# One routing table's matmul operand in another layout, written ahead of the table of superblock sizes

### Which function is being tuned?

```python
xn = layernorm(x)                                    # x: (2, 1024, 512), 2048 tokens
attn = einsum('bes,st->bet', xn, Wr + Wc) + bias     # decay matrices, a scan along each row
probs = softmax(xn.reshape(-1, 512) @ gate_w)        # 8 experts
topk_w, topk_idx = top_k(probs, 2); topk_w /= topk_w.sum(-1)
# for each (token, choice) pair, sorted by expert:
h = silu(rows @ w1[e]) * (rows @ w3[e])              # 512 -> 1792
y = h @ w2[e]                                        # 1792 -> 512
out = x + attn + sum over the two choices of topk_w * y
```

### What was edited?

The operand `pick_rest` has the pair number (32 of them) as its outermost index instead of its innermost, so the 140 columns that one product reads lie side by side. VectorE's multiplication still runs over parts, tiles and pairs in the old order, with the pairs innermost, and so writes neighbouring elements 140 elements apart. The two instructions that make the operand now stand ahead of the eight that work out the size of each superblock.

```diff
-        pick_rest = place("pick_rest", [P, 2, REST, NKT], BF16, x_at)
+        pick_rest = place("pick_rest", [P, NKT, 2, REST], BF16, x_at)
...
+            chain(dve.tensor_tensor(rest_hot[:, :, :], tile_const[:, FIRST:NTAB, :], by_tile(tile_b[:, :], REST),
+                                    ALU.is_equal))
+            in_tiles(pick_rest.rearrange("p k a n -> p a n k"), rest_hot, REST).then_inc(rest_ready, 1)
             chain(dve.tensor_scalar(Q[2][:, :, :], Q[1][:, :, :], 0.0, None, ALU.is_gt))
             for _, less in SIZES[:-1]:
                 chain(dve.scalar_tensor_tensor(Q[2][:, :, :], Q[1][:, :, :], float(less), Q[2][:, :, :],
...
             dve.tensor_copy(tab[:, :, :], tab_f[:, :, :]).then_inc(tab_ready, 1)
-            chain(dve.tensor_tensor(rest_hot[:, :, :], tile_const[:, FIRST:NTAB, :], by_tile(tile_b[:, :], REST),
-                                    ALU.is_equal))
-            in_tiles(pick_rest, rest_hot, REST).then_inc(rest_ready, 1)
             for h in range(2):
                 lo13(0, 0, 0, h)
...
                     last = pe.matmul(rest_ps.rearrange("p (a n) -> p a n", a=2), pick_lane[:, :, kt],
-                                     pick_rest[:, :, :, kt], start=(kt == 0), stop=(kt == NKT - 1))
+                                     pick_rest[:, kt, :, :], start=(kt == 0), stop=(kt == NKT - 1))
```

### What does the profiler show before the change?

The page is one execution under the profiler, slowest core; times in us unless marked ns, Lnnn a source line. Parts: engine busy times, 40 slices in busy tenths (PEclk is TensorE's granted clock), DMA queues, the critical chain, the costliest instruction groups (busy, mean ns, idle before and its releaser), DMA issues.

```text
span 1088.5 us, 16923 instructions
## 1 busy us (share of the span) xinstructions
PE 1041.8 (96%) x5934; PEld 904.9 (83%) x5935; DVE 500.1 (46%) x728; ACT 395.0 (36%) x635; POOL 337.9 (31%) x246
## 2 busy tenths in 40 slices
PE   3499999999999999999999999999999999999995
PEld 2279999888888888989889898899988888888884
DVE  7744525335453526444353434535344343634452
ACT  5413322433343323432334333343333423343323
POOL 4123311344123512343113421134211461144323
PEclk9669999999999999999999999999999999999998
DMA  7765234542264434534065340653406534444425
GB/s 281 243 214 195 59 116 135 109 164 56 81 201 91 123 116 139 131 128 117 20 193 102 110 131 5 193 106 106 136 0 193 107 117 126 135 96 164 136 64 104
DMA packets 101038, 137.20 MB, mean 126 GB/s; under 512 B 9216, under 2 KB 69632, under 8 KB 100928
## 3 DMA queue, kind: packets, MB, share of 16 engines
q1 hardware_dynamic: 88304, 106.27, 29.7%
q0 software_dynamic: 12688, 30.32, 13.8%
HBM read 118.15 MB, written 22.61 MB: 129 GB/s over the span
## 4 chain that ended last, share of the span: by engine, by line
PE 94%; DVE 3%; ACT 1%; issue 1%; DMA 0%; ACTq 0%; DVEq 0%
PE up_ps L1151 59%; PE out_ps L1170 32%; PE up_ps L1054 2%; PE out_ps L1115 1%; ACT xn L661 1%; DVE dv L793 0%; DMA dv<-_L_attn_decay_value_dram 0%; ACT xnT L641 0%; DVE pick_rest L902 0%; DVE stats L802 0%; PE out_ps L1076 0%; DVE pick_lane L911 0%; PE out_ps L1085 0%; DVE xnT L824 0%; DVE sb_tab L947 0%
## 5 line engine op out<-in xcount | busy, mean ns | idle before, releaser
L1151 PE MATMUL up_ps<-xT_hi,w_hi 128*128 128x272 f32 (+1 forms) x1344 | 433.8, 323 | 1.4 <-DVE xT_lo L965 1.4
L1151 PE MATMUL up_ps<-xT_lo,w_hi 128*128 128x272 f32 (+1 forms) x1344 | 433.9, 323 | 0.0
L1151 PE MATMUL up_ps<-xT_hi,w_lo 128*128 128x272 f32 (+1 forms) x1344 | 433.7, 323 | 0.0
L546 POOL TENSOR_TENSOR w_lo<-w_raw,w_hi 128x1024 fp32r<-128x1024 f32 x57 | 151.8, 2663 | 566.2 <-ACT w_hi L706 566.2
L1151 PEld LDWEIGHTS up_ps<-xT_hi,w_hi 128*128 128x128 f32 x1344 | 253.7, 189 | 20.2 <-DVE xT_lo L965 1.8
L1029 DVE TENSOR_TENSOR g<-up_ps,silu 128x272 f32<-128x272 f32 (+1 forms) x168 | 87.9, 523 | 395.8 <-PE up_ps L1151 395.8
L1151 PEld LDWEIGHTS up_ps<-xT_lo,w_hi 128*128 128x128 f32 x1344 | 253.7, 189 | 18.4
L1151 PEld LDWEIGHTS up_ps<-xT_hi,w_lo 128*128 128x128 f32 x1344 | 253.7, 189 | 17.4
L739 ACT ACTIVATE gT_hi<-g 128x272 fp32r<-128x272 f32 (+1 forms) x168 | 83.8, 499 | 351.6 <-DVE g L1029 351.6
L1170 PE MATMUL out_ps<-w_hi,gT_hi 128*128 128x512 f32 (+1 forms) x504 | 198.0, 393 | 0.0
L1170 PE MATMUL out_ps<-w_hi,gT_lo 128*128 128x512 f32 (+1 forms) x504 | 196.9, 391 | 0.0
(11 more groups left out here) (145 smaller groups left out, 466.5 us busy)
## 6 DMA issues: line engine op xcount, KB each, us to landing
w_raw<-in_L_ffn_w_dram SPq DMA_DIRECT2D x177, 512.0 KB, 5.6
xs<-in_L_attn_x_dram SPq DMA_DIRECT2D x8, 512.0 KB, 7.5
xn_rows<-xn SPq DMA_DIRECT2D x16, 256.0 KB, 2.4
base_x<-xn_rows SPq DMA_DIRECT2D x16, 256.0 KB
out_dram<-base_sum POOLq DMA_DIRECT2D x16, 256.0 KB, 5.7
x_rows<-xn_rows,gather_ids POOLq DMA_INDIRECT x40, 5.5
slot_w<-token_weights,scatter_ids POOLq DMA_INDIRECT x40, 2.4
out_dram<-x_rows,scatter_ids POOLq DMA_INDIRECT x36, 5.4
```

The costliest lines, as they stand in the source:

```text
L546: pool.tensor_tensor(w2_lo[W2_BUF[c]][:, :], raw[RAW_BUF[c]][:, W13:W13 + W2E], w2_hi[W2_BUF[c]][:, :].bitcast(F32), ALU.subtract).then_in ...
L1151: last = pe.matmul(bank[:, 0:n], lhs[:, block], rhs[:, k, first:first + n], start=(i == 0), stop=(i == 3 * DC - 1))
```

### How long did it take before?

| | |
|---|---|
| Time, median of 3 runs | 1088.75 us (1088.71 to 1089.68) |
| The profiled execution, its own time | 1090.07 us |
| Its span | 1088.5 us |
| TensorE (PE) busy | 1041.8 us, 96% |
| VectorE (DVE) busy | 500.1 us, 46% |
| ScalarE (ACT) busy | 395.0 us, 36% |
| GpSimd (POOL) busy | 337.9 us, 31% |
| Chain that ended last | PE 94%, DVE 3%, ACT 1%, issue 1% |

### Faster or slower?

Run time went up by 0.96%.

The change makes the kernel slower. The median went from 1088.73 us (1086.98 to 1089.68, four runs) to 1099.10 us (1098.60 to 1099.27, four runs), a ratio of 1.0096 (95% interval 1.0079 to 1.0114), about 10.4 us. The profiled execution of the new kernel took 1099.27 us, with a span of 1097.7 us, 9.2 us longer than the span before.

What follows compares the result with a forecast made beforehand. TensorE's chain from the rest products into the first up products sets the end. The fourth turn starting near 60.6 instead of 63.15 us, plus 1 us from the last part, saves 3.5 us: 1085.2 us, range 1083.3 to 1087.2.

Steps and rivals of the forecast that it cites:

- The write was expected to take 4.7 to 5.1 us: VectorE's multiplication making the operand, now writing 2-byte elements 280 bytes apart, was to slow from 2.49 to 4.7 to 5.1 us.
- The warning that it might cost twice as much: Strongest way to a slower end: strided write 9 to 10 us, fourth turn at 65 us, time 1090 us; slower 0.04.
- The operand is ready at about the same time: On VectorE, starting the multiplication some 2.5 us earlier was to offset its longer write, with the operand ready near 55 us.
- The 32 products that read the operand: TensorE's rest products, 140 columns each, were to fall from about 250 to 120 to 130 ns, saving some 4 us.
- The fourth of the five turns: On TensorE, it waits for the first xT_lo, about 2.3 us later, so starts near 60.6 us instead of 63.15.
- The clock: TensorE's clock, partly at half speed from 72 to 76 us: rising at its old time would lose half the gain.

### Why was the prediction wrong?

The main cause of the measured 10.4 us: VectorE's multiplication that makes the operand `pick_rest`, now writing each 2-byte element 280 bytes from the one before, took 19.79 us instead of 2.49, so the operand was ready at 69.98 us instead of 55.22 and TensorE stood still for 15.4 us. With the same layout at the old place, behind the table of sizes, the kernel took 1099.11 us and the write 19.78 us; with the change kept and only the loops turned, so that neighbours are written in turn, it took 1085.18 us and the instruction 7.65 us.

Point by point:

- **The write was expected to take 4.7 to 5.1 us: this is the step that failed.** The prediction took the rate of VectorE's f32 subtractions, 1.15 ns an element, as the one to which the 16-bit multiplication would fall (4480 elements at that rate are 5.14 us, just above its own range). It took 19.79 us. The assumed rate exists, but only near by: with the outputs 4 bytes apart the same multiplication took 5.14 us, 1.15 ns an element. At 16 bytes it is 4.56 ns and at 280 bytes 4.41 ns. The row that gave the rate was of contiguous elements, and none of the rows that the prediction names has a bf16 write with such a step. The warning that it might cost twice as much, 9 to 10 us, was half of what came.
- **"The operand is ready at about the same time" fell with it.** The move ahead of the table of sizes did bring the start forward, from 52.73 to 50.19 us, and the move alone, with the old layout, gave 1087.43 us (ratio 0.9981 to 1.0003). A gain of 2.5 us in the start can't pay for 17.3 us in the length.
- **The 32 products that read the operand were expected to be bound by their columns, fetched 64 bytes apart, and not by their weights: right.** With the columns side by side they take 0.93 us for eight, 116 ns each, where 120 to 130 were predicted and 250 measured before. From the first product to the first up product TensorE needs 9.75 us instead of 12.97, although it waits 1.5 us for rows in between.
- **The fourth of the five turns of the gathered rows was expected to wait for VectorE's first low part (`xT_lo`), some 2.3 us later than before.** That `xT_lo` came at 74.64 us instead of 57.41, but with TensorE's own work as late, the fourth turn followed the products ahead of it without a wait.
- **The clock: the gain was underestimated.** The prediction said that half of the gain would be lost if the clock rose at its old time, and took it to follow the work mostly. The first 192 up products took 24.51 us instead of 27.15, because the granted clock was already at 1.00 when they began; before, it was at 0.50 there.
- **Left out: the gathers.** The prediction said nothing of GpSimd, which issues the gathers of the rows that TensorE turns. One gather's issue was held for 18.96 us, until the write had ended, its rows arrived only at 72.66 us, and TensorE waited 1.5 us for them. It is a second cost of the same long instruction, and beside the late operand a small one: with the new layout at the old place TensorE had its rows when it needed them, and the kernel took as long. What a gather held so long would cost with the operand in time no run shows; the turn of its rows could not have begun before 72.66 us either.

The sum, from the two traces: the operand 14.75 us later (the first product at 70.03 instead of 55.28), 3.22 us back from there to the first up product, 2.64 us back in the first 192 up products, and 0.3 us lost behind them; 14.75 - 3.22 - 2.64 + 0.3 = 9.2 us, the difference of the spans.

Two rules of the Trainium skill bear on this. Its page "Advanced Engine Details and Errata", section "SBUF Cachelines", says that the on-chip memory has lines of 16 bytes, that at least two accesses to a line are needed to hide its latency, and that a different line at each access costs. By that rule a step of 4 bytes goes at full rate and a step of 16 does not. The measurements agree in part: 4.56 ns at 16 bytes is four times the 1.15 ns at 4 bytes, but 1.15 ns is itself twice the 0.56 ns of contiguous elements. The page "SBUF — State Buffer" of the Trainium skill, section "Who interferes with whom", says that a VectorE instruction with two inputs in this memory contends with a GpSimd instruction that reads it, and that the second to be issued waits until the first has ended. The held gather agrees: issued 1.2 us into the multiplication, it ended 0.36 us after it. The same section adds that this kind of multiplication was not seen to stall the DMAs that GpSimd issues; here it stalled an indirect one for 18.96 us, and the measurement decides.

What stays open is why a 2-byte element written 280 bytes from its neighbour costs 4.41 ns when a 4-byte one, 560 bytes from its neighbour, costs 1.77. No run here tells that.

### What carries over to other kernels?

A layout that suits the reader moves its stride to the writer, and the two strides have different prices: here the reader gained 0.13 us on each of 32 products, 4.3 us, and the writer lost 17.3 us on one instruction. Before a 16-bit tensor is written across its layout, try the loops the other way round, with the stride on the input: the same 4480 multiplications took 7.65 us instead of 19.79. And don't price a strided write by a row of contiguous elements, whatever its type; time one such instruction by itself in a stretch where nothing else runs.

### What did the runs show of the hardware that was not expected?

A strided read is much cheaper than a strided 2-byte write on VectorE: 1.71 ns an element with one input 64 bytes apart and the output contiguous, 4.41 ns with the output 280 bytes apart, and 0.56 ns with inputs and output contiguous.

TensorE's clock rose earlier with the contiguous operand than with the strided one. In the four traces in which a product's columns lie side by side the granted clock reached 1.00 before the first up product; in the two with columns 64 bytes apart it was still at 0.50 there. In one of the four, that with the four extra multiplications, it did not last: after 1.61 us without work on TensorE it fell back to 0.50 in the up products, and the first 192 of them took 25.95 us. No run changed the columns alone, so their part in the clock is not shown. The windows of the kernel before and of the change with its loops turned; columns are the stretch, its length, then PE, PEld, DVE, ACT and POOL busy, the granted clock, and the DMA share and rate. Before, TensorE was busy with products and turns from 55.28 us, its products fetching columns 64 bytes apart, and the granted clock stayed at 0.50 (1.2 GHz) until the up products had run for some time:

```profile
58.00:62.00 4.00, 4.00 (x19) 2.78 (x18) 0.93 (x3) 1.20 (x2) 4.00 (x5) 0.50 0.47 147
62.00:64.00 2.00, 2.00 (x10) 1.57 (x9) 0.55 (x1) 0.00 (x0) 0.73 (x2) 0.50 0.95 360
...
72.00:74.00 2.00, 2.00 (x11) 2.00 (x10) 0.68 (x1) 0.00 (x0) 0.00 (x0) 0.50 0.03 4
74.00:76.00 2.00, 2.00 (x17) 2.00 (x16) 0.88 (x2) 0.67 (x2) 0.00 (x0) 0.93 0.60 36
```

With the columns side by side and the loops turned, products and turns ran without a pause from 58.45 us, and the clock was at 1.00 (2.4 GHz) from about 64 us on, before the first up product at 65.90:

```profile
58.00:62.00 4.00, 3.55 (x24) 3.46 (x25) 3.39 (x4) 1.21 (x2) 3.69 (x3) 0.50 0.69 196
62.00:64.00 2.00, 2.00 (x17) 1.95 (x16) 0.89 (x2) 0.60 (x1) 2.00 (x5) 0.53 1.22 403
64.00:66.00 2.00, 0.59 (x6) 0.35 (x4) 1.35 (x3) 0.60 (x1) 0.45 (x1) 1.00 0.35 131
```

The span with the loops turned is 5.2 us shorter than before (1083.3 against 1088.5). Of these, 2.5 us stand ahead of VectorE's instruction that writes the row numbers for the first gathers (`ids`), in code that is the same in both. From that instruction to its first up product the kernel with turned loops takes 19.67 us (46.23 to 65.90), no less than the 19.51 us before (48.74 to 68.25): TensorE still waits 3.4 us for the operand and 1.9 us for the rows of a gather that the multiplication held. But its first 192 up products take 24.43 us instead of 27.15, so the gain behind `ids` is the clock's.
